# Ranking of keys and the context's kernel network run as one unrolled stage

**Profiler page.** The page is one execution under the profiler, slowest core; times in us unless marked ns, Lnnn a source line. Parts: engine busy times, 40 slices in busy tenths (PEclk is TensorE's granted clock), DMA queues, the critical chain, the costliest instruction groups (busy, mean ns, idle before and its releaser), DMA issues. The chain is left out here.

```text
span 2062.5 us, 45185 instructions
## 1 busy us (share of the span) xinstructions
PE 1617.5 (78%) x15505; PEld 1300.3 (63%) x15505; DVE 1169.0 (57%) x2914; ACT 668.6 (32%) x1633; POOL 601.0 (29%) x584
## 2 busy tenths in 40 slices
PE   4357499999978994764999699999960739888986
PEld 3334167767757773332676699999960429777965
DVE  6965357676654666992555455565548553333323
ACT  1024145554523331552666122222220003222333
POOL 0024012122120111001011656656606740444033
PEclk8579689999989997776999899999965869999987
DMA  1400111212121122564344100000022349999941
GB/s 50 111 27 16 40 43 45 71 46 69 44 64 53 47 67 110 222 236 154 135 153 153 41 10 13 13 10 13 8 63 83 105 172 391 397 397 398 399 171 59
DMA packets 147408, 242.35 MB, mean 118 GB/s; under 512 B 23953, under 2 KB 112626, under 8 KB 141554
## 3 DMA queue, kind: packets, MB, share of 16 engines
q1 hardware_dynamic: 97970, 179.41, 24.9%
q10 hardware_dynamic: 40128, 36.53, 5.3%
q0 software_dynamic: 9216, 25.18, 3.5%
HBM read 152.55 MB, written 88.50 MB: 117 GB/s over the span
## 5 line engine op out<-in xcount | busy, mean ns | idle before, releaser
L1914 POOL TENSOR_TENSOR xa_bands<-xa_band,xa_mine 128x1548 f32<-128x1548 f32 x64 | 202.8, 3200 | 3.8 <-PE xa_pS L1972 3.6
L1972 PEld LDWEIGHTS xa_pS<-xa_kept,xa_bands 128*128 128x128 f32 x1536 | 182.7, 193 | 4.7 <-DVE xa_kept L2063 0.7
L1972 PE MATMUL xa_pS<-xa_kept,xa_bands 128*128 128x128 f32 x1536 | 183.2, 276 | 0.2 <-DVE xa_kept L2063 0.2
L2511 DVE COPY moe_xgT<-moe_pG 128x256 f32<-128x256 f32 x160 | 68.0, 425 | 198.7 <-PE moe_pG L2308 198.7
L2318 PE MATMUL moe_pU<-moe_xgT,moe_we 128*128 128x128 f32 x1280 | 171.3, 277 | 0.4 <-DMA moe_we<-L_ffn_experts 0.3
L2318 PEld LDWEIGHTS moe_pU<-moe_xgT,moe_we 128*128 128x128 f32 x1280 | 157.3, 193 | 1.3 <-DMA moe_we<-L_ffn_experts 0.7
L2024 ACT ACTIVATE xa_prob<-xa_pS,xa_negmax 128x128 f32<-128x128 f32 x256 | 73.2, 369 | 255.7 <-DVE xa_negmax L2072 255.7
L2362 ACT ACTIVATE moe_g<-moe_pU 128x128 f32<-128x128 f32 x160 | 44.5, 278 | 240.4 <-PE moe_pU L2318 239.3
L434 POOL TENSOR_TENSOR sa_ks<-sa_g 128x512 f32<-128x512 f32 x32 | 40.0, 1272 | 246.8 <-DVE sa_g L759 246.8
L2324 PE MATMUL moe_pD<-moe_we,moe_h 128*128 128x256 f32 x320 | 109.5, 424 | 0.3 <-DVE moe_h L2516 0.3
L2308 PE MATMUL moe_pG<-moe_ident,moe_xg 128*128 128x128 f32 x320 | 62.8, 279 | 51.2 <-DMA moe_xg<-rows 51.2
(11 more groups left out here) (535 smaller groups left out, 4051.4 us busy)
## 6 DMA issues: line engine op xcount, KB each, us to landing
moe_we<-L_ffn_experts SPq DMA_DIRECT2D x162, 384.0 KB, 6.8
rows<-ff_zeros SPq DMA_DIRECT2D x16, 1280.0 KB, 5.1
results<-la_zeros SPq DMA_DIRECT2D x16, 1280.0 KB, 4.9
moe_xg<-rows SPq DMA_DIRECT2D x80, 256.0 KB, 6.4
results<-moe_yg ACTq DMA_DIRECT2D x80, 256.0 KB
sa_rank<-ranks SPq DMA_DIRECT2D x16, 768.0 KB
xa_x<-x SPq DMA_DIRECT2D x32, 128.0 KB, 2.0
x<-xa_xo ACTq DMA_DIRECT2D x32, 128.0 KB, 1.7
```

The lines of the kernel that those rows point to most:

```text
L1914: nc.gpsimd.tensor_tensor(bands[:, g, :, :].rearrange("p a (m r) -> p a m r", r=3), band[:].rearrange("p (m r) -> p m r", r=3).unsqueeze(1 ...
L1972: mm = nc.tensor.matmul(pS[g % 2][:, t * P:(t + 1) * P], bands[:, g, 3 * t + c, 0:P], kept[:, g, t, c:c + S], start=False, stop=t == TILES ...
L2511: V.tensor_copy(xgT[:, i % 2, :, :].rearrange("p c t -> p (c t)"), pG[i % 2][:, 0:D]).then_inc(s_xgT, 1)
```

**Old kernel.**

- time, median of 3: 2060.6 us (2057.01 to 2061.41)
- the profiled execution's own time: 2064.31 us
- span of its profile: 2062.5 us
- mean granted TensorE clock over the span: 0.889 of full speed
- TensorE busy in the span: 1617.5 us (78%)
- VectorE busy in the span: 1169.0 us (57%)
- ScalarE busy / GpSimd busy: 668.6 us / 601.0 us

**Computes.**

```python
# layer 0, attention: which keys each query keeps
q_i = (x @ idx_wq).reshape(B_, L_, N_IDX_HEAD, D_HEAD)
k_i = x @ idx_wk
s_i = jax.nn.relu(jnp.einsum('bthd,bsd->bths', q_i, k_i))
I = jnp.einsum('bths,h->bts', s_i, idx_w)
I = jnp.where(local[None], jnp.inf, I)
I = jnp.where(causal[None], -jnp.inf, I)
_, idx = jax.lax.top_k(I, kk)

# layer 1, cross-attention: the kernels from the context
eh = _gelu(_ln(historical_data @ hist_W + hist_b, hist_ln_g, hist_ln_b))
aw = _gelu(eh @ ctx_W1 + ctx_b1) @ ctx_W2 + ctx_b2
aw = jax.nn.softmax(aw, axis=1)
cc = jnp.sum(eh * aw, axis=1)
kp = _gelu(_ln(cc @ kg_W1 + kg_b1, kg_ln_g, kg_ln_b)) @ kg_W2 + kg_b2
kernels = jax.nn.softmax(kp.reshape(B, H, K1 * K2), axis=-1)
```

**Patch.** The two functions become one stage, written out without loops. In each of eight rounds the engines take one pair of ranked batches and two context batches, in the order below. The queries, keys and spare columns share a bank so that eight banks serve both parts. GELU writes straight to the kept `eh` tensor; the copy by GpSimd and its double buffer go. The context's weights are loaded by ScalarE's queue at the stage's start, no longer by SyncE's behind the tokens; the next stage's weights are issued by SyncE behind the last context batch. The serial tail is the same.

```diff
-def rank_keys_0(nc, x_in, ranks, hidden, w, prefetch=()):
+def rank_and_context(nc, x_in, ranks, hidden, kernels, w, early, prefetch=()):
...
+        pX, pQ, pI = ph.bank("pX"), ph.bank("pQ"), [ph.bank("pI0"), ph.bank("pI1")]
+        pK = pQ[:, 2 * P:4 * P]
+        pT, pE, pU, pH = ph.bank("pT"), ph.bank("pE"), ph.bank("pU"), ph.bank("pH")
+        pA = pT[:, 2 * P:3 * P]
...
         def _(sp):
...
+            for p in range(1, NP):
+                if p + 1 < NP:
+                    load_tokens(p + 1)
+                load_context(2 * p)
+                load_context(2 * p + 1)
             for tensors in prefetch:
                 tensors.load(sp)
+
+            sp.wait_ge(s_row, B)
+            sp.dma_start(sc[:], score_row[:]).then_inc(s_sc, 16)
...
         def _(pe):
...
+            def context(t):
+                if 0 <= t - 3 < B:
+                    score(t - 3)
+                if t < B:
+                    turn_context(t)
+                if 0 <= t - 2 < B:
+                    turn_encoded(t - 2)
+                if t < B:
+                    encode(t)
+                if 0 <= t - 2 < B:
+                    hidden_layer(t - 2)
+
+            turn_tokens(0)
+            queries_keys(0)
+            index_scores(0)
+            early.wait(pe)
+            for p in range(NP):
+                if p + 1 < NP:
+                    turn_tokens(p + 1)
+                context(2 * p)
+                if p + 1 < NP:
+                    queries_keys(p + 1)
+                context(2 * p + 1)
+                if p + 1 < NP:
+                    index_scores(p + 1)
+            for t in range(B, STEPS):
+                context(t)
...
         def _(act):
...
+            early.load(act)
...
+            def encoded(b):
+                act.wait_ge(s_e4, b + 1)
+                nc.scalar.activation(eh[:, b, :], e4[:], ACT.Gelu).then_inc(s_eh, 1)
...
         def _(dve):
...
+            def context(t):
+                if 0 <= t - 1 < B:
+                    normed(t - 1)
+                if t < B:
+                    encode(t)
+
+            for p in range(NP):
+                scores_of(p)
+                if p == 0:
+                    early.wait(dve)
+                context(2 * p)
+                ranks_of(p)
+                context(2 * p + 1)
+            context(B)
...
-            def keep(b, i):
-                pool.wait_ge(s_eh, b + 1)
-                nc.gpsimd.tensor_copy(eh[:, bass.ds(b, 1), :].rearrange("p o n -> p (o n)"), ehs[:, i, :]).then_inc(s_kept, 1)
...
-                rank_keys_0(nc, x, ranks, hidden, w, [context_1, sparse_0])
-                context_kernels_1(nc, kernels, w, context_1)
+                rank_and_context(nc, x, ranks, hidden, kernels, w, context_1, [sparse_0])
```

More of the change, by code:

```diff
@@ L179 @@
 NEVER = -1e30
-def rank_keys_0(nc, x_in, ranks, hidden, w, prefetch=()):
+def rank_and_context(nc, x_in, ranks, hidden, kernels, w, early, prefetch=()):
     with ExitStack() as ctx:
-        ph = Phase(nc, ctx, "rk0")
+        ph = Phase(nc, ctx, "rc")
         NP = B // 2
         wq, wk = ph.sb("wq", [P, KC, HI * DH]), ph.sb("wk", [P, KC, P])
-        wi, ident = ph.sb("wi", [P, HI]), ph.sb("ident", [P, P])
+        wi, ident_x = ph.sb("wi", [P, HI]), ph.sb("ident_x", [P, P])
         cap, floor, never = ph.sb("cap", [P, W]), ph.sb("floor", [P, W]), ph.sb("never", [P, W])
@@ L200, in rank_keys_0 @@
         rank, hid = ph.sb("rank", [P, 2, W], BF16), ph.sb("hid", [P, 2, S], BF16)
-        pT, pQ, pK, pI = ph.bank("pT"), ph.bank("pQ"), ph.bank("pK"), [ph.bank("pI0"), ph.bank("pI1")]
+        ident, diag, hw, hb, hg, hbb, w1, b1, w2, b2 = early.get("ident diag hw hb hg hbb w1 b1 w2 b2")
+        k1, kb1, kg, kb, k2, kb2 = early.get("k1 kb1 kg kb k2 kb2")
+        c, cT = ph.sb("c", [P, 2, D]), ph.sb("cT", [P, KC, P])
+        e1, e2, e3 = ph.sb("e1", [P, C]), ph.sb("e2", [P, C]), ph.sb("e3", [P, C])
@@ new lines, in rank_and_context @@
+        e4 = ph.sb("e4", [P, C])
+        eh, ehT, t1 = ph.sb("eh", [P, B, C]), ph.sb("ehT", [P, C // P, P]), ph.sb("t1", [P, P])
+        score_row = ph.sb("score_row", [1, B * S])
+        stats, mv, var, rstd, half_power, spare = (ph.sb(n, [P, k]) for n, k in (("stats", 6), ("mv", 2), ("var", 1), ("rstd", 1), ("half_power", 1), ("spare", 1)))
+        sc, neg, ex, esum, er, aw = ph.sb("sc", [B, S]), ph.sb("neg", [B, 1]), ph.sb("ex", [B, S]), ph.sb("esum", [B, 1]), ph.sb("er", [B, 1]), ph.sb("aw", [B, S])
@@ new lines, in rank_and_context @@
+        awT, awd = ph.sb("awT", [P, B]), ph.sb("awd", [P, B, B])
+        cc, ccT = ph.sb("cc", [B, C]), ph.sb("ccT", [P, C // P, B])
+        u1, u2, u3, u4, uT = ph.sb("u1", [B, D]), ph.sb("u2", [B, D]), ph.sb("u3", [B, D]), ph.sb("u4", [B, D]), ph.sb("uT", [P, KC, B])
+        kp, kmax, kd, ksum, kr, kout = ph.sb("kp", [B, H * TAPS]), ph.sb("kmax", [B, H]), ph.sb("kd", [B, H * TAPS]), ph.sb("ksum", [B, H]), ph.sb("kr", [B, H]), ph.sb("kout", [B, H * TAPS])
+        kout3 = ph.sb("kout3", [B, 3, H * 3, 3])
@@ L202, in rank_keys_0 @@
+        pX, pQ, pI = ph.bank("pX"), ph.bank("pQ"), [ph.bank("pI0"), ph.bank("pI1")]
+        pK = pQ[:, 2 * P:4 * P]
+        pT, pE, pU, pH = ph.bank("pT"), ph.bank("pE"), ph.bank("pU"), ph.bank("pH")
+        pA = pT[:, 2 * P:3 * P]
         s_r = ph.sem("r")
         s_w, s_x, s_stored = ph.sem("weights"), ph.sems("x"), ph.sems("stored")
-        s_turned, s_xT, s_q, s_qs, s_i, s_iv, s_rank, s_hid = (ph.sem(n) for n in ("turned", "xT", "q", "qs", "i", "iv", "rank", "hid"))
+        s_turned_x, s_xT, s_q, s_qs, s_i, s_iv, s_rank, s_hid = (ph.sem(n) for n in ("turned_x", "xT", "q", "qs", "i", "iv", "rank", "hid"))
@@ L205, in rank_keys_0 @@
+        s_half = ph.sem("half")
+        s_c = ph.sems("c")
+        s_turned, s_cT, s_e, s_stats, s_rstd, s_en, s_e4, s_eh = (ph.sem(n) for n in ("turned", "cT", "e", "stats", "rstd", "en", "e4", "eh"))
+        s_ehT, s_ehTs, s_h, s_t1, s_a, s_row = (ph.sem(n) for n in ("ehT", "ehTs", "h", "t1", "a", "row"))
+        s_sc, s_tail_v, s_tail_a, s_tail_p, s_tail_g, s_out = (ph.sem(n) for n in ("sc", "tail_v", "tail_a", "tail_p", "tail_g", "out"))
         block = ctx.enter_context(nc.Block())
@@ L207, in rank_keys_0 @@
             (wq[:], w["L0_attn_idx_wq"].rearrange("(c p) n -> p c n", p=P)), (wk[:], w["L0_attn_idx_wk_twice"].rearrange("(c p) n -> p c n", p=P)),
-            (wi[:], to_all(w["L0_attn_idx_w"])), (ident[:], w["ident"]), (cap[:], w["rank_cap"]), (floor[:], w["rank_floor"]),
+            (wi[:], to_all(w["L0_attn_idx_w"])), (ident_x[:], w["ident"]), (cap[:], w["rank_cap"]), (floor[:], w["rank_floor"]),
             (never[:], w["rank_never"]), (later[:], w["rank_later"]),
@@ L212, in rank_keys_0, with load_tokens, load_context, _ @@
         NV = 17 + 6 + 2
+        STEPS = B + 3
         @block.sync
         def _(sp):
+            def load_tokens(p):
+                wait(sp, s_turned_x, p - 1)
+                sp.dma_start(x[:, p % 2, :, :], x_in[2 * p:2 * p + 2].rearrange("o p d -> p o d")).then_inc(s_x[p % 2], 16)
+            def load_context(b):
+                wait(sp, s_turned, b - 1)
+                sp.dma_start(c[:, b % 2, :], w["ctx_1024"][b]).then_inc(s_c[b % 2], 16)
             for to, of in loads:
                 sp.dma_start(to, of).then_inc(s_w, 16)
[L219 to L223, removed]
+            load_tokens(0)
+            load_tokens(1)
+            load_context(0)
+            load_context(1)
+            for p in range(1, NP):
[3 more added lines that the diff above has]
+                load_context(2 * p + 1)
             for tensors in prefetch:
                 tensors.load(sp)
+            sp.wait_ge(s_row, B)
+            sp.dma_start(sc[:], score_row[:]).then_inc(s_sc, 16)
+            sp.wait_ge(s_tail_v, 29)
+            sp.dma_start(kernels.rearrange("s b n -> b s n"), kout3[:].rearrange("b s n r -> b s (n r)")).then_inc(s_out, 16)
+            sp.wait_ge(s_out, 16)
+        @block.gpsimd
+        def _(pool):
+            nc.gpsimd.memset(half_power[:], -0.5).then_inc(s_half, 1)
+            pool.wait_ge(s_half, 1)
+            early.wait(pool)
+            def power(b):
+                pool.wait_ge(s_stats, 4 * b + 4)
+                wait(pool, s_en, 2 * b)
+                nc.gpsimd.tensor_tensor(rstd[:], var[:], half_power[:], ALU.pow).then_inc(s_rstd, 1)
+            def shift(b):
+                pool.wait_ge(s_en, 2 * b + 2)
+                wait(pool, s_eh, b)
+                nc.gpsimd.tensor_tensor(e4[:], e3[:], hbb[:], ALU.add).then_inc(s_e4, 1)
+            for t in range(B + 1):
+                if t > 0:
+                    shift(t - 1)
+                if t < B:
+                    power(t)
+            pool.wait_ge(s_tail_v, 11)
+            nc.gpsimd.tensor_tensor(rstd[0:B, :], var[0:B, :], half_power[0:B, :], ALU.pow).then_inc(s_tail_g, 1)
         @block.tensor
@@ L229, in _, with turn_tokens, queries_keys @@
             pe.wait_ge(s_w, 16 * len(loads))
```

(240 more changed lines are left out.)

204 lines of the change are left out of this document (removed).

**Outcome.** New time over old: 0.9819, so faster.

The changed kernel takes 2024.34 us (median of 4, 2022.71 to 2027.05) against 2060.82 us (2057.01 to 2061.41) for the kernel before: ratio 0.9819, 95% interval 0.9805 to 0.9834, 36.5 us by the medians. The forecast was 2044 us with a range down to 2030: the right direction, and less than half of what came.

The account below looks back on a forecast made before the run. VectorE was taken to bound the merged stage: start 15 + 4, rounds 152 + 8, tail 46 give 225 us in place of 242. That is 17 us less, so 2044 us, between 2030 and 2057.

Parts of the forecast that it names:

- The forecast's mechanism: In the merged stage, context work on VectorE goes between its ranking work, TensorE works where it waited, and VectorE sets the end.
- VectorE's work on the context: In the merged stage, VectorE's share 0.711 of the old 77 us context loop, put at 55 us.
- VectorE's start: At the stage's beginning, 15 us plus 4 us because 16 weight loads share the queues with the first tokens.
- VectorE's ranking: In the merged stage's rounds, ranking on VectorE takes 97 us, as in the kernel before.
- stalls of VectorE: Over the eight rounds, an allowance of 1 us a round, 8 us, for the chain through the engines.
- drain and tail: Behind the rounds, the old tail from 196 to 242 us stays, 46 us.
- end of the stage: Start 15 + 4, rounds 152 + 8 and 46 us behind them: 225 us in place of 242.
- the copy was on no path: GpSimd's removed copy in the context part was on no path that ends last; no time was credited for it.
- a ranking matmul's 441 ns: In the ranking, taken as a matmul's time at the low clock, to judge how context matmuls lengthen at clock 0.50.
- later stages stay as they are: Behind the changed stage, no difference in time was expected.
- The way to the slower side: In the rounds, TensorE stays low-clocked, its chain pacing 24 us each; stage 257 us, kernel near 2076; chance of slower 0.09.

**Why the prediction was right in direction and less than half in size.**

The forecast's mechanism held: TensorE now works on the context while VectorE ranks, and VectorE sets the end. That is why the direction was right. Two steps failed. In the sum of the stage, VectorE's work on the context (55 us) and its stalls (8 us) were put too high: they measured 48.0 and 0.7 us. And the difference in later stages was put at nothing, without a reason: it was 9.7 us in the traces.

**Main cause: VectorE no longer waits through the context.** Before, VectorE worked on the ranking from 15.4 to 112 us while TensorE was idle most of the time (busy 7.67 of 20 us), and in the context loop behind it waited 18.6 us for TensorE, with the change of stages, and 11.7 us for GpSimd. In turn, both pieces of work take VectorE 143.0 us, from 21.4 to 164.5 us, with 0.7 us of waiting in all; before they took from 15.4 to 196.0 us. With everything else of the change kept and the two parts run one after the other, the stage ended 25.5 us later and the kernel took 2051.15 us in place of 2024.34. So the order alone is worth 26.8 of the 36.5 us.

**What was mis-sized in the stage.** The forecast had its end at 225 us; it came at 209.8, 15.2 us earlier.

| term | forecast, us | measured, us |
|---|---|---|
| VectorE's start | 19 | 21.4 |
| VectorE's ranking | 97 | 94.3 (the 143.0 less the two below) |
| VectorE's work on the context | 55 | 48.0 (sum of its groups) |
| stalls of VectorE | 8 | 0.7 |
| drain and tail | 46 | 45.4 |
| end of the stage | 225 | 209.8 |

- The 55 us were the busy share of one 10 us window, 0.711, times the loop's whole 77 us. That includes the loop's filling, when VectorE was less busy (4.68 of 10 us between 120 and 130 us), and it carries over a collision that the change removes. The sum of VectorE's groups of instructions was the better source: 51.9 us before.
- The collision: before, the instruction that normalises a context batch took 807 ns in the 14 batches in which it ran beside GpSimd's copy of an earlier batch, and 546 ns in the two without. In the changed kernel, without the copy, it took 544 ns, 3.7 us less for all 16. The forecast said that the copy was on no path. Its own duration was not, but it lengthened what VectorE did beside it. With the copy put back the stage ended 4.1 us later, 2.7 us of it through the ranking's widest addition, 1559 ns on the mean in place of 1218. The Trainium skill (GPSIMD Engine Reference, section Specifications) says that GpSimd's interface to the on-chip memory is shared with VectorE, with contention for VectorE's two-port modes and for instructions with two inputs from there; the 1559 ns against 1218 ns of an instruction with two such inputs agree.
- The 8 us of stalls were an allowance for a TensorE at the low clock. It did not stay there: busy 12 to 15 of 20 us, it was granted 0.83 to 0.91, against 0.50 in the ranking alone with 7.67 of 20. And it had slack beyond that: with the matmuls of the context network's hidden layer done twice, 9.7 us more of TensorE in the rounds, the kernel took 2023.15 us. The allowance had no price from a row either: the forecast took a ranking matmul's 441 ns for its time at the low clock, but the same matmul took 441 ns in a window granted 1.00 (10 to 20 us) and 437 ns in one granted 0.50 (80 to 100 us).

**What the forecast denied: "later stages stay as they are".** They did not. The change moved 16 weight loads from SyncE's queue to ScalarE's, which the forecast saw only as a later start. In the kernel before, one DMA issue by ScalarE at the start of the linear attention, some 700 us behind the stage, took 9.6 us; after, 1.2 us. The kernel before with these loads on ScalarE's queue and nothing else changed was faster by a ratio of 0.9956, 9 us, with an issue of 1.2 us; its two stages ended 3.1 us earlier as well, so the issue need not be all of it. The changed kernel with the loads on SyncE's queue lost 6 us by the medians, with an issue of 8.7 us, though its stage ended as early. How the loads lead to the long issue stays open. They are 2768 packets of ScalarE's queue (42896 in the whole run, 40128 without them); whether that count matters was not tried.

**The sum.** 32.1 us in the stage and 9.7 us from there to the linear attention, about 8.4 of them in that issue, make up the 41.7 us by which the spans of the two traces differ. By the medians it is 36.5 us, with 34 to 40 us by the interval of the ratio: the profiled execution of the kernel before was 3.5 us over its median and that of the changed kernel 1.6 us under its own. The way to the slower side, TensorE at the low clock pacing each round at 24 us, did not come: a round of one pair of ranked batches and two context batches took 17.9 us (143.0 / 8).

**What to carry to other kernels.**

Where two independent stages follow each other and different engines limit them, add up the limiting engine's own work over both, from the groups of instructions and not from a window's share; if the other engine fits beside it, expect the sum (here it was met with 0.7 us of waiting), and an allowance for stalls needs a row that asks for it. Instructions that are off every path still count when they run beside the limiting engine's: look at which of its instructions are longer in their company. And a load moved to another engine's queue can change an issue far behind it, here some 900 us later, so compare the issue times behind the stage too.

**What the runs showed of the hardware that was not expected.**

- A DMA issue by ScalarE held it for 8.7 to 9.6 us, the last 3 to 4 us of it with the DMA queues at 28 to 34 GB/s. It came in both kernels that had loaded 16 weights by SyncE's queue some 900 us earlier, and in none of the five that had loaded them by ScalarE's.
- GpSimd's copy of 128x512 elements, 0.61 us long, lengthened a 128x2048 bf16 addition on VectorE from 1218 to 1672 ns in six cases of eight (in one of the other two the copy itself took 1.70 us), and a 128x512 normalisation from 546 to 807 ns in 14 of 16.
- TensorE busy for about two thirds of the time (12.3 to 14.9 of 20 us) was granted 0.83 to 0.91 of its clock, and 0.50 at 7.67 of 20 us.
